# The seam between attention and experts: weight splits in pieces among the last query tiles, and tile 0's hidden split inside the routing

### Which function is being tuned?

```python
x = x + attention(layernorm(x), Qw, Kw, Vw)          # one head, causal
t = layernorm(x) @ W_in + b_in                       # (4096, 256)
topv, topi = top_k(softmax(t @ W_gate + b_gate), 2)  # 8 experts
mid = relu(einsum('nd,edh->neh', t, W1) + b1)        # hidden width 1024
eout = einsum('neh,ehd->ned', mid, W2) + b2
out = x + (sum over the two chosen experts of route * eout) @ W_out + b_out
```

### What was edited?

The weight splits of tile 0's expert (`w1h`, `w1l` for the first layer, `w2h`, `w2l` for the second; h on ScalarE, l on VectorE) become items of one piece each and get other places in the plan. The high part of tile 0's hidden output moves from VectorE to ScalarE (`ma`), and both its halves (`ma`, `md`) become items within the last routing. TensorE waits for each piece of the second-layer weights in tile 0 and not for all of them. For tile 2 the first-layer weights are requested ahead of the token rows and of the wait for the last scatter. The last two routing units, which shared one grouping of their steps, get one each.

```diff
-        if u >= NH - 1:
+        if u == NH - 1:
+            steps = [steps[0] + steps[1], steps[2], steps[3], steps[4] + steps[5], steps[6] + steps[7], steps[8]]
+        elif u == NH:
             steps = [steps[0] + steps[1], steps[2] + steps[3], steps[4] + steps[5], steps[6] + steps[7], steps[8]]
...
-    for anchor, item in ((("qk", NT - 1, NCH - 1), ("first_loads",)), (("pv", NT - 1, 3), ("w1h",)),
-                         (("tp", NT - 1, 5), ("w1l", 0)), (("tp", NT - 1, 6), ("w1l", 1)),
-                         (("pv", NT - 1, 5), ("w2h", 0)), (("pv", NT - 1, 5), ("x0t",)),
-                         (("pv", NT - 1, 6), ("x0l",)), (("pv", NT - 1, 6), ("x0h",)),
-                         (("pv", NT - 1, 7), ("hq", 1)), (("pv", NT - 1, 7), ("hq", 0)),
-                         (("fin", NT - 1), ("rq", 0)), (("ln2", NH, 2), ("rq", 1)), (("fT", NH), ("w2h", 2)),
-                         (("fT", NH), ("rq", 2)), (("fT", NH), ("hq", 2)), (("t", NH, 1), ("rq", 3)),
-                         (("t", NH, 1), ("hq", 3)),
-                         (("ln2", NH, 2), ("w2l", 0)), (("place", NH, 2), ("w2l", 2))):
-        plan.insert(plan.index(anchor) + 1, item)
+    U, L = NH - 1, NT - 1
+    for anchor, items in ((("qk", L, NCH - 1), [("first_loads",)]),
+                          (("pv", L, 1), [("w1h", 0)]),
+                          (("ln2", U, 1), [("w1l", 0)]),
+                          (("ex", L, 6), [("w1h", 1)]),
+                          (("tp", L, 5), [("w1l", 1)]),
+                          (("ex", L, 7), [("w2h", 0), ("w2h", 1)]),
+                          (("tp", L, 6), [("w2h", 2), ("w2h", 3)]),
+                          (("pre", U), [("w2l", 0)]),
+                          (("pv", L, 5), [("x0t",)]),
+                          (("tp", L, 7), [("w2l", 1)]),
+                          (("pv", L, 6), [("x0h",), ("x0l",)]),
+                          (("pv", L, 7), [("hq", 0), ("hq", 1), ("w2l", 2), ("w2l", 3)]),
+                          (("fin", L), [("rq", 0)]),
+                          (("ln2", NH, 2), [("rq", 1), ("ma", 0), ("md", 0)]),
+                          (("fT", NH), [("hq", 2), ("ma", 1), ("md", 1), ("rq", 2), ("ma", 2)]),
+                          (("t", NH, 1), [("hq", 3), ("rq", 3), ("ma", 3)]),
+                          (("place", NH, 1), [("md", 2), ("md", 3)])):
+        at = plan.index(anchor) + 1
+        plan[at:at] = items
...
+                if first:
+                    sp.dma_start(w1r[p], W1[bass.ds(e, 1), :, :].rearrange("a (c q) n -> q (a c) n", q=P))\
+                      .then_inc(in_w1[p], 16)
+                    sp.wait_ge(scattered, 16 * K2 * NT)
                 sp.wait_ge(xt_full, done)
                 sp.wait_ge(idx_done, done)
                 sp.dma_start(xr[p][:], xs[bass.ds(r, TS), :].rearrange("(a q) d -> q a d", q=P))\
                   .then_inc(in_x[p], 16)
                 if not first:
                     sp.wait_ge(w1_lo, q1)
-                sp.dma_start(w1r[p], W1[bass.ds(e, 1), :, :].rearrange("a (c q) n -> q (a c) n", q=P))\
-                  .then_inc(in_w1[p], 16)
+                    sp.dma_start(w1r[p], W1[bass.ds(e, 1), :, :].rearrange("a (c q) n -> q (a c) n", q=P))\
+                      .then_inc(in_w1[p], 16)
...
             sp.wait_ge(tables, 1)
-            sp.wait_ge(scattered, 16 * K2 * NT)
             load(EARLY, EARLY % 2, True)
...
                 elif it[0] == "w1h":
-                    for c in range(DC):
-                        split_w1(0, 1, c)
+                    split_w1(0, 1, it[1])
                 elif it[0] == "w2h":
-                    for q in range(it[1], it[1] + 2):
-                        split_w2(0, 1, q)
+                    split_w2(0, 1, it[1])
+                elif it[0] == "ma":
+
+                    q = it[1]
+                    at = slice(2 * q, 2 * q + 2)
+                    act.wait_ge(relu_done, q + 1)
+                    nc.scalar.copy(midT[0][:, at, :], mid[:, at, :]).then_inc(mid_hi, 1)
...
                     pe.wait_ge(mid_lo, t * HQ + (q + 1))
+                    if first:
+                        pe.wait_ge(w2_lo, q + 1)
                     if q == 0:
-                        pe.wait_ge(w2_lo, HQ if first else HQ * t)
+                        if not first:
+                            pe.wait_ge(w2_lo, HQ * t)
...
+            def mid_low(t, q):
+                at = slice(2 * q, 2 * q + 2)
+                dve.wait_ge(mid_hi, t * HQ + (q + 1))
+                dve.tensor_tensor(midT[1][:, at, :], mid[:, at, :], f32(midT[0][:, at, :]),
+                                  ALU.subtract).then_inc(mid_lo, 1)
...
                 elif kind == "w2l":
-                    for q in range(it[1], it[1] + 2):
-                        split_w2(0, 1, q)
+                    split_w2(0, 1, it[1])
+                elif kind == "md":
+                    mid_low(0, it[1])
...
-                for q in range(HQ):
+                for q in range(HQ if tables_here else 0, HQ):
                     at = slice(2 * q, 2 * q + 2)
                     dve.wait_ge(relu_done, t * HQ + (q + 1))
                     dve.tensor_copy(midT[0][:, at, :], mid[:, at, :]).then_inc(mid_hi, 1)
-                    dve.wait_ge(mid_hi, t * HQ + (q + 1))
-                    dve.tensor_tensor(midT[1][:, at, :], mid[:, at, :], f32(midT[0][:, at, :]),
-                                      ALU.subtract).then_inc(mid_lo, 1)
+                    mid_low(t, q)
```

### What does the profiler show before the change?

The page is one execution under the profiler, slowest core; times in us unless marked ns, Lnnn a source line. Parts: engine busy times, 40 slices in busy tenths (PEclk is TensorE's granted clock), DMA queues, the critical chain, the costliest instruction groups (busy, mean ns, idle before and its releaser), DMA issues.

```text
span 1098.3 us, 20832 instructions
## 1 busy us (share of the span) xinstructions
PE 1056.5 (96%) x6867; PEld 952.3 (87%) x6867; DVE 884.7 (81%) x2346; ACT 546.9 (50%) x1214; POOL 196.5 (18%) x253
## 2 busy tenths in 40 slices
PE   6979999999999999999868999999999999999988
PEld 5868888888888888888767999999999999999967
DVE  4769887778777777776678899999999999999656
ACT  2334344444443444444443666665665665665443
POOL 1001110111110111111111222322322322322200
PEclk9789999999999999999999999999999999999979
DMA  9846433234133131010405676677677667677584
GB/s 311 277 150 201 151 110 114 86 130 134 45 112 107 39 125 40 26 43 30 135 25 195 214 245 236 214 243 241 215 239 242 213 227 254 209 233 252 168 297 164
DMA packets 130244, 183.72 MB, mean 167 GB/s; under 512 B 15039, under 2 KB 94724, under 8 KB 130182
## 3 DMA queue, kind: packets, MB, share of 16 engines
q1 hardware_dynamic: 123366, 166.12, 46.3%
q0 software_dynamic: 6816, 16.83, 4.4%
HBM read 121.62 MB, written 63.12 MB: 168 GB/s over the span
## 4 chain that ended last, share of the span: by engine, by line
PE 86%; DVE 5%; DMA 4%; issue 2%; ACT 1%; SPq 1%; POOL 0%; POOLq 0%; DVEq 0%; ACTq 0%
PE ps_e L1059 12%; PE ps_o L1034 10%; PE ps_e L1061 6%; PE ps_h L39 6%; PE ps_h L40 6%; PE ps_h L41 6%; PE ps_s L39 6%; PE ps_s L41 5%; PE ps_s L40 5%; PE ps_o L1036 5%; PE ps_t L1019 5%; PE ps_m L39 2%; PE ps_m L40 2%; PE ps_m L41 2%; DMA w1r<-in_L_ffn_W_dram 1%
## 5 line engine op out<-in xcount | busy, mean ns | idle before, releaser
L1059 PE MATMUL ps_e<-w,midTh 128*128 128x512 f32 x624 | 225.2, 400 | 4.1 <-DVE midTl L1392 4.1
L736 ACT ACTIVATE mid<-ps_h,b1s 128x256 f32<-128x256 f32 x312 | 131.8, 478 | 173.2 <-PE ps_h L41 169.2
L1061 PE MATMUL ps_e<-w,midTl 128*128 128x256 f32 x624 | 176.9, 283 | 0.0
L703 POOL DMA_INDIRECT expert_rows<-esb,eidx x78 | 103.0, 1321 | 348.8 <-DVE esb L1414 336.2
L1059 PEld LDWEIGHTS ps_e<-w,midTh 128*128 128x128 f32 x624 | 118.1, 189 | 29.9 <-DVE midTl L1392 4.4
L783 ACT ACTIVATE scores<-scores,negm 128x512 f32<-128x512 f32 (+2 forms) x144 | 98.8, 687 | 90.5 <-DVE negm L1256 90.5
L1061 PEld LDWEIGHTS ps_e<-w,midTl 128*128 128x128 f32 x624 | 118.2, 189 | 0.0
L1250 DVE CUSTOM_DVE_ANT_0 scores<-ps_s,causal 128x512 f32<-128x512 f32 (+2 forms) x144 | 92.9, 645 | 30.5 <-PE ps_s L41 20.4
L1392 DVE TENSOR_TENSOR midTl<-mid,midTh 128x512 fp32r<-128x512 f32 x156 | 108.1, 693 | 5.3
L1034 PE MATMUL ps_o<-V,PT0h 128*128 128x512 f32 x272 | 104.6, 417 | 7.2 <-DVE PT0l L1263 7.2
L688 POOL DMA_INDIRECT routed_rows<-trow,slot x64 | 63.7, 995 | 230.2 <-DVE slot L1343 215.9
(11 more groups left out here) (224 smaller groups left out, 2825.3 us busy)
## 6 DMA issues: line engine op xcount, KB each, us to landing
scores<-in_L_ffn_W_dram SPq DMA_DIRECT2D x38, 1024.0 KB, 5.2
routed_rows<-pad SPq DMA_DIRECT2D x17, 2056.0 KB, 10.3
w1r<-in_L_ffn_W_dram SPq DMA_DIRECT2D x19, 1024.0 KB, 5.2
w2r<-in_L_ffn_W_dram SPq DMA_DIRECT2D x19, 1024.0 KB, 7.6
xr<-routed_rows SPq DMA_DIRECT2D x39, 257.0 KB, 2.7
yt<-expert_rows SPq DMA_DIRECT2D x16, 512.0 KB, 5.0
b2s<-in_L_ffn_b_dram SPq DMA_DIRECT2D x39, 128.0 KB
xn<-in_L_attn_x_dram SPq DMA_DIRECT2D x16, 256.0 KB, 3.4
```

What stands on the lines that cost most here:

```text
L703: pool.indirect_dma_start(yk, bass.IndirectOffsetOnAxis(ap=eidx[p][:, s:s + 1], axis=0), esb[p][:, s, :], None, bounds_check=K2 * S - 1, o ...
L736: r = nc.scalar.activation(mid[:, h, :], ps_h[q % 2][:, k * TS:(k + 1) * TS], ACT.Relu, bias=b1s[p][:, h:h + 1])
L1059: pe.matmul(ps_e[p][s][:], mh, w2[wp][:, h].rearrange("q k d -> q (k d)"), start=(h == 0), stop=False)
L1061: last = pe.matmul(ps_e[p][s][:, 0:D], ml, w2[wp][:, h, 0, :], start=False, stop=(h == HC - 1))
```

### How long did it take before?

| | |
|---|---|
| median of 3 runs | 1096.66 us (1095.91 to 1100.21) |
| the profiled execution's own time | 1100.15 us |
| its span in the trace | 1098.3 us |
| granted TensorE clock, mean | 0.98 |
| TensorE (PE) busy | 1056.5 us, 96% |
| VectorE (DVE) busy | 884.7 us, 81% |
| ScalarE (ACT) busy | 546.9 us, 50% |
| chain that ended last | PE 86%, DVE 5%, DMA 4%, issue 2% |
| PE in 40 slices of 27.5 us | 8, 6, 8 tenths in slices 20 to 22 (522 to 604 us), 9 in nearly all others |

### Faster or slower?

New time over old: 0.9941, so faster.

| | before | after |
|---|---|---|
| median | 1096.87 us (5 runs, 1095.91 to 1101.86) | 1090.19 us (5 runs, 1089.18 to 1092.01) |
| ratio, 95% interval | | 0.9941 [0.9913, 0.9969] |
| profiled execution, span in the trace | 1100.15, 1098.3 us | 1092.01, 1090.2 us |

The change is 6.7 us faster; the interval reaches from 3.4 to 9.5 us.

What follows compares the result with a forecast made beforehand. The prediction took the chain of waits over VectorE, the loads' queue and ScalarE as the bound: table 4.0 us earlier (4.7 gained, finish 0.7 late) plus 0.5 at ScalarE's cut, about 4.5 us, so 1092.0 us, range 1088.5 to 1096.0.

Steps and rivals of the forecast that it cites:

- the path runs over VectorE's table and the loads: Between last query tile and third expert tile: weight landings follow their issue, which follows the expert table VectorE finishes at 584.92.
- TensorE keeps what is gained: After the third expert tile: TensorE is busy nearly throughout, so what is gained earlier stays.
- The feared slowdown: Before the last query tile's exponentials: ScalarE stalls 8 us for the first expert's weights, giving 1100 us.
- VectorE's relief behind the finish: From last query tile's finish to expert table: VectorE loses pieces and casts (2.0 us), two subtractions move (1.4); together 4.7 us.
- The 0.5 us for the first-layer pieces in the last query tile: ScalarE's cut at 550 us loses a two-microsecond block, worth perhaps 0.5 us.
- The finish, predicted 0.7 us late: Just before the finish: three more second-layer pieces, 1.9 us, where VectorE was idle 1.15 us, make it 0.7 us late.
- the weight load ahead of the token rows: Behind the table: first weight load goes ahead of token rows and their waits, 0.6 us for first split, little later.

Runs made afterwards that it cites:

- the first half: Kernel before with only unit 15's routing steps regrouped and the first-layer weight pieces at their new places; 1091.25 us, ratio 0.9955.
- the second half: Changed kernel with unit 15's routing steps grouped as before and the first-layer weight pieces at their old places; 1092.31 us, ratio 0.9954.

### Why was the prediction right, and which step failed?

The prediction gave 1092.0 us, between 1088.5 and 1096.0; measured were 1090.19 us against 1096.87, a ratio of 0.9941 [0.9913, 0.9969]. That is 0.59% faster; "faster by over 0.5%" had been given 0.40 and "within 0.5%" 0.53, and the interval leaves both open. The main cause of the gain is a pair of about equal halves on one path. TensorE hardly waits for VectorE any more within the last query tile, so its last attention product ends 4.5 us earlier; and VectorE has 4.6 us less to do between the last finish and the expert table that all later weight loads wait for. Put in alone, the first half gave a ratio of 0.9955 and the second 0.9954. The prediction had the second half right and gave the first almost nothing.

**That the path runs over VectorE's table and the loads, and that TensorE keeps what is gained, held.** The table came 5.36 us earlier, the token rows of tile 4 were reached 6.31 us earlier, and the run ended 6.7 us earlier in the medians; the differences between these three stay below the 1.85 us by which kernels with the same code differ from the table to tile 4's rows. The feared slowdown, ScalarE waiting for the first expert's weights that are now wanted some 7 us earlier, did not occur: its first split of them starts at 543.43 us right behind its exponentials, without idle time.

**VectorE's relief behind the finish, predicted 4.7 us, held.** With this part alone the way from finish to table took 17.36 us and not 21.96, so 4.60 us. The pieces of the second layer now stand ahead of the finish, the four casts are on ScalarE, and two subtractions lie in gaps of the routing. What each of these gave was not measured alone.

**The 0.5 us for the first-layer pieces in the last query tile is the step that failed.** The prediction looked at ScalarE, where a block of two microseconds was cut, and named the size from there. What bound this stretch was TensorE waiting for VectorE: 1.66 us for normalized rows, 2.41 us for the picks of the routing, right ahead of which a subtraction of weights of 1.22 us stood on VectorE, and then products at half clock, 0.63 us each and not 0.40. With the whole change the first wait is gone, the second is 0.57 us, and the products behind it run at full clock. Regrouping the routing steps alone ended the last product 1.52 us earlier; with the weight pieces' new places as well it was 4.51 us. The term was nine times too small. The idle times stood in TensorE's timeline of before.

**The finish, predicted 0.7 us late against the last product, was 1.8 us late.** The prediction counted on VectorE's idle 1.15 us there. But the product now came 4.5 us earlier, so that idle time was no longer there: four small operations of the routing and two weight pieces were still to start on VectorE when the product was done. With the second half of the change alone, where the product ends as before, the finish was 0.56 us late, near the prediction. With the two pieces put behind the finish, the finish came 1.2 us earlier than in the changed kernel, and the table, at full clock, 8.51 us earlier than before the change.

**A cost that the prediction did not have: the clock.** Since the finish was held while TensorE was early, TensorE stood 2.90 us idle in the profiled execution and then ran the next 256-wide products in 0.41 us and not 0.28 (granted clock 0.50 from 563 to 569 us). VectorE waited 2.27 us for the last `t` product and not 0.54, and the table came 1.96 us later than in the kernel with the token rows requested ahead of the weights, which differs only behind the table and ran this stretch at full clock, behind 2.88 us of idle time. So the idle time alone does not decide it, and how often the loss occurs is not known. The Trainium skill, "TensorE: Matmul & The Clock Gate", Part 1, "What's actually happening", says that at its start one and the same kernel has a different number of slow matmuls from run to run. The traces show a difference of this kind in the middle of two kernels that are alike up to there: the 256-wide products behind the idle time took 0.41 us in the one and 0.28 us in the other.

**That the weight load ahead of the token rows is worth 0.6 us for the first split and little later did not hold for the split.** The prediction named this gain and left it out of its sum. The request did come sooner, 1.39 us behind the table and not 2.08. But the token rows, now requested 0.64 us behind a megabyte, took 5.18 us, and TensorE stood 4.14 us for them; ScalarE, in order, splits the rows ahead of the weights, so the weights' split began 8.74 us behind the table and not 7.27. With the rows first again the split began 7.36 us behind the table and tile 3's rows came 0.54 us sooner after it, but kernels with the same request order differ by 1.0 us there, and the time was 1090.64 us: no difference that can be measured. The Trainium skill, "DMA: Bandwidth & Descriptors", "Two DMAs through the same engine are not ordered", says that within one queue of an engine the pieces of transfers start in order. The trace agrees with that: the same 257 KB requested first could be worked on 2.86 us after the request (575.54 to 578.40). No run separates the order from the load that the megabyte puts on the same engines.

So the total came out near the forecast by luck as much as by insight: in the profiled execution one gain that was missed, about 4.0 us, was mostly used up by two losses that were missed, 1.1 to 1.3 us at the finish and 2.0 us of clock. Whether the other runs had the loss of clock is not known, and the interval of the times, 3.4 to 9.5 us, cannot tell.

### What carries over to other kernels?

In a stretch where two engines hand work to and fro, list the idle times of the engine that bounds it, and ask what its releaser did just before; a weight split of 1.2 us stood right ahead of a tiny selection that TensorE waited 2.4 us for, and with the split moved and the routing steps regrouped 0.6 us of that wait were left and the half clock behind it was gone. Work moved into an idle gap fits only as long as the gap is there: if the same change makes the gap's other end earlier, the work holds it up. Where single spans scatter by more than the effect, measure stages from a mark that all versions pass unchanged.

### What was not expected of the hardware?

Two nearly equal idle times of TensorE, 2.90 and 2.88 us, were followed by the half and by the full clock. Shorter ones were followed by the half clock too: 2.41 us before the change (granted 0.64 from 555.2 to 560 us), and 2.18 us with the routing steps regrouped alone (0.69 from 553.5 to 559 us).

From the rows of tile 4 to the end, the same work took between 476.6 and 481.6 us in the seven profiled executions (each span less the start of those rows), and the way to the mark between 528.8 and 533.1 us. The trace shows where these five microseconds lie: behind tile 4's rows TensorE ran the same 3318 matmuls in 468.3 to 473.3 us of busy time and stood idle 8.0 to 9.6 us, so it is the speed of the matmuls that differs by five microseconds; the waits differ by 1.6. The times of whole runs go with the mean granted clock: in 35 runs of the kernel before, a mean of 0.989 goes with 1091.1 to 1092.4 us and one of 0.978 with 1098.2 to 1101.2 us. What sets the clock from run to run was not tried.

Runs of like clock compare more closely. With a mean of 0.983 or 0.984 the medians are 1096.2 us before (14 runs), 1092.8 with the first half of the change alone (3), 1092.4 with the second alone (7), 1090.8 with the whole change (3) and 1089.8 with the two weight pieces behind the finish (5). That is the order in which the table comes in the traces but for the two halves, which are too close to be told apart. Such a comparison leaves out what a change does to the mean clock itself.
